# Layer norms' inverse roots, split remainders and whole splits moved from VectorE and ScalarE to GpSimd in a two-layer transformer kernel

### What is the reference?

```python
x = _layernorm(x + _L0_attn_ref(x, L0_attn_Wq, L0_attn_Wk, L0_attn_Wv, L0_attn_Wo), axis=-1)      # a0: rotary attention
x = _layernorm(x + _L0_xattn_ref(x, ctx_1024, ctx_1024), axis=-1)                                  # x0: causal, per-head slope bias
x = _layernorm(x + _L0_ffn_ref(...), axis=-1)                                                      # f0: 64 tokens chosen of each 512
x = _layernorm(x + _L1_attn_ref(...), axis=-1)                                                     # a1: attention with Gaussian bias
x = _layernorm(x + _L1_xattn_ref(ctx_1024, ctx_1024, x, mask_Bx1xSxS2_if1, ...), axis=-1)          # x1: masked cross attention
x = _layernorm(x + _L1_ffn_ref(...), axis=-1)                                                      # top 2 of 8 experts
```

```python
energy = jnp.einsum('nqhd,nkhd->nhqk', q, k)
energy = jnp.where(mask == 0, jnp.float32(-1e+20), energy)
attn = jax.nn.softmax(energy / np.sqrt(D), axis=3)
out = jnp.einsum('nhqk,nkhd->nqhd', attn, v).reshape(n, q_len, E)
return out @ Wo.T + bo
```

### What does the change do?

It changes where and in which steps some operations run, in four places:

- The layer norm of a0 and a1 (each chunk). Before, VectorE ran at step 41 the statistics, the aggregation and an inverse square root by three Newton rounds, then the offset. Now it runs the statistics at step 41 and the aggregation at step 42, and GpSimd at step 42 adds eps, negates the mean, raises to the power -0.5 and multiplies (four operations). ScalarE's normalisation of four tiles at step 43 becomes two tiles at 43 and two at 44.
- The first remainder of a0's splits (eight jobs) goes from VectorE to GpSimd, in the same or a neighbouring step.
- The split of x0's keys (four jobs) and of x0's query rows (four) was ScalarE, VectorE, ScalarE, GpSimd. Now all four operations are GpSimd's, one in each of four steps in a row.
- The split of x1's queries (four jobs) likewise, after ScalarE has copied the projection from PSUM into `rbuf` (`take`), which now is what frees bank 7.

```diff
     def source(self, n):
 
-        j = self.jobs[n]
-        return {"rope": self.g.fbuf[n % 2][:, :], "psum": self.g.bank[7][:, :], "sbuf": j["src"]}[j["kind"]]
+        return self.g.fbuf[n % 2][:, :]
...
-    def first_rest(self, dve, n):
-
-        dve.wait_ge(*self.s1_ready.at(n + 1))
-        after(dve, self.s3_ready, n - 1)
-        self.g.nc.vector.tensor_tensor(self.g.rbuf[n % 2][:, :], self.source(n), self.part(n, 0), ALU.subtract)\
+    def first_rest(self, pool, n):
+
+        pool.wait_ge(*self.s1_ready.at(n + 1))
+        after(pool, self.s3_ready, n - 1)
+        self.g.nc.gpsimd.tensor_tensor(self.g.rbuf[n % 2][:, :], self.source(n), self.part(n, 0), ALU.subtract)\
             .then_inc(self.r1_ready.sem, 1)
+
+    def take(self, act, n):
+
+        act.wait_ge(*self.projected.at(n + 1))
+        after(act, self.r1_ready, n)
+        self.g.nc.scalar.copy(self.g.rbuf[0][:, :], self.g.bank[7][:, :]).then_inc(self.taken.sem, 1)
+
+    def alone(self, pool, n, piece):
+
+        g, nc, j = self.g, self.g.nc, self.jobs[n]
+        source, rest = (g.rbuf[0][:, :] if j["kind"] == "psum" else j["src"]), g.rbuf[1][:, :]
+        s1, s2, s3 = (self.part(n, i) for i in range(3))
+        if piece == 0:
+            if j["kind"] == "psum":
+                pool.wait_ge(*self.taken.at(n + 1))
+            sem, before = self.written[n % NPARTS].at(self.writes(n - 1, n % NPARTS))
+            if before > 0:
+                pool.wait_ge(sem, before)
+            nc.gpsimd.tensor_copy(s1, source).then_inc(self.s1_ready.sem, 1)
+        if piece == 1:
+            pool.wait_ge(*self.s1_ready.at(n + 1))
+            nc.gpsimd.tensor_tensor(rest, source, s1, ALU.subtract).then_inc(self.r1_ready.sem, 1)
+        if piece == 2:
+            pool.wait_ge(*self.r1_ready.at(n + 1))
+            nc.gpsimd.tensor_copy(s2, rest).then_inc(self.s2_ready.sem, 1)
+        if piece == 3:
+            pool.wait_ge(*self.s2_ready.at(n + 1))
+            nc.gpsimd.tensor_tensor(s3, rest, s2, ALU.subtract).then_inc(self.s3_ready.sem, 1)
...
-    def norm(self, act, c):
+    def count(self, dve, c):
+
+        g, nc = self.g, self.g.nc
+        dve.wait_ge(*self.added.at(c + 1))
+        for i in range(TC):
+            last = nc.vector.bn_stats(g.stats[:, i, :], self.Y[c][:, i, :])
+        last.then_inc(self.counted.sem, 1)
+
+    def aggregate(self, dve, c):
+
+        g, nc = self.g, self.g.nc
+        dve.wait_ge(*self.counted.at(c + 1))
+        if c >= 1:
+            dve.wait_ge(*self.moments.at(c))
+        for i in range(TC):
+            last = nc.vector.bn_aggr(g.meanvar[:, i, :], g.stats[:, i, :])
+        last.then_inc(self.aggregated.sem, 1)
+
+    def root(self, pool, c):
+
+        g, nc = self.g, self.g.nc
+        n = slice(c % 2 * TC, c % 2 * TC + TC)
+        scale, offset = g.scale[c // 2][:, n], g.offset[c // 2][:, n]
+        pool.wait_ge(*self.aggregated.at(c + 1))
+        nc.gpsimd.tensor_scalar(scale, g.meanvar[:, 0:TC, 1], EPS, None, ALU.add).then_inc(self.rooted.sem, 1)
+        nc.gpsimd.tensor_scalar(offset, g.meanvar[:, 0:TC, 0], -1.0, None, ALU.mult).then_inc(self.rooted.sem, 1)
+        pool.wait_ge(*self.rooted.at(3 * c + 2))
+        nc.gpsimd.tensor_tensor(scale, scale, g.minus_half[:, :], ALU.pow).then_inc(self.rooted.sem, 1)
+        pool.wait_ge(*self.rooted.at(3 * c + 3))
+        nc.gpsimd.tensor_tensor(offset, offset, scale, ALU.mult).then_inc(self.moments.sem, 1)
+
+    def norm(self, act, c, tiles=range(TC)):
 
         g, nc = self.g, self.g.nc
         act.wait_ge(*self.moments.at(c // self.alone + 1))
-        for i in range(TC):
+        for i in tiles:
             n = c % 2 * TC + i
             last = nc.scalar.activation(g.X[:, c * TC + i, :], self.Y[c][:, i, :], ACT.Identity,
                                         scale=g.scale[c // 2][:, n:n + 1], bias=g.offset[c // 2][:, n:n + 1])
-        last.then_inc(self.normed.sem, 1)
+        if tiles[-1] == TC - 1:
+            last.then_inc(self.normed.sem, 1)
...
@@ -345,7 +347,7 @@
     def project_alone(self, pe, n):
         g, nc, j = self.g, self.g.nc, self.jobs[n]
-        bank = g.line.bank7(pe, self.r1_ready.at(n + 1))
+        bank = g.line.bank7(pe, self.taken.at(n + 1))
         nc.tensor.matmul(bank[:, :], j["w"][0], j["src"], start=True, stop=True).then_inc(self.projected.sem, 1)
     def rotate(self, dve, n):
@@ -2112,7 +2174,7 @@
         post_a1 = Post(g, "pa1", core_a1, g.w("a1_o"), bias=True, streamed=True)
         split_x1 = Split(g, [dict(kind="psum", w=[g.w("x1_q")], src=xt[c], to=rows_q[0], query=True)
-                                    for c in range(NC)], None, NC)
+                                    for c in range(NC)], None, NC, name="x1_query")
         core_x1 = Core(g, B, 2, bias="batch", extra=zeros)
         core_x1.sums = g.Y, depths.HN
         router = Router(g)
@@ -2355,13 +2417,6 @@
                         split_a0.copy_values(act, c)
                     if at == 5:
                         split_a0.second_part(act, 2 * c + 1)
-                for c in range(NC):
-                    if step == 24 + 4 * c:
-                        if c == 0:
-                            act.wait_ge(*ctxt_in.at(16))
-                        split_x0_keys.first_part(act, c)
-                    if step == 26 + 4 * c:
-                        split_x0_keys.second_part(act, c)
                 for i, at in enumerate((21, 29, 41, 51)):
                     if step == at:
                         mask.copy(act, i)
@@ -2369,14 +2424,10 @@
                     at = step - 16 * c
                     if at == 37:
                         post_a0.copy(act, c)
-                    if at == 43:
-                        post_a0.norm(act, c)
+                    if at in (43, 44):
+                        post_a0.norm(act, c, range(2 * at - 86, 2 * at - 84))
                     if at == 45:
                         post_a0.copy_x(act, c)
-                    if at == 46:
-                        split_x0.first_part(act, c)
-                    if at == 48:
-                        split_x0.second_part(act, c)
                 if step == 63:
                     act.wait_ge(*tables_in.at(16 * 19))
                 post_x0.run("scalar", act, step)
@@ -2398,14 +2449,12 @@
                     at = step - second_base - 16 * c
                     if at == 37:
                         post_a1.copy(act, c)
-                    if at == 43:
-                        post_a1.norm(act, c)
+                    if at in (43, 44):
+                        post_a1.norm(act, c, range(2 * at - 86, 2 * at - 84))
                     if at == 45:
                         post_a1.copy_x(act, c)
                     if at == 47:
-                        split_x1.first_part(act, c)
-                    if at == 49:
-                        split_x1.second_part(act, c)
+                        split_x1.take(act, c)
                 post_x1.run("scalar", act, step)
             line.scalar(act, second_line, side)
@@ -2418,8 +2467,6 @@
             dve.wait_ge(*first_in.at(48))
             split_a0.rotate(dve, 0)
             split_a0.rotate(dve, 1)
-            split_a0.first_rest(dve, 0)
-            split_a0.first_rest(dve, 1)
             def side(step):
                 for c in range(1, NC):
@@ -2427,25 +2474,20 @@
                     if at == 0:
                         split_a0.rotate(dve, 2 * c)
                     if at == 2:
-                        split_a0.first_rest(dve, 2 * c)
                         split_a0.rotate(dve, 2 * c + 1)
-                    if at == 5:
-                        split_a0.first_rest(dve, 2 * c + 1)
                 for n in range(8):
                     if step == (15 + n if n < 4 else 29 + n):
                         mask.make(dve, n)
                 for c in range(NC):
-                    if step == 25 + 4 * c:
-                        split_x0_keys.first_rest(dve, c)
                     at = step - 16 * c
                     if at == 39:
                         if c == 0:
                             dve.wait_ge(*x_in.at(16))
                         post_a0.add(dve, c)
                     if at == 41:
-                        post_a0.take_moments(dve, c)
-                    if at == 47:
-                        split_x0.first_rest(dve, c)
+                        post_a0.count(dve, c)
+                    if at == 42:
+                        post_a0.aggregate(dve, c)
                 if step == 63:
                     dve.wait_ge(*tables_in.at(16 * 19))
                 post_x0.run("vector", dve, step)
@@ -2470,9 +2512,9 @@
                     if at == 39:
                         post_a1.add(dve, c)
                     if at == 41:
-                        post_a1.take_moments(dve, c)
-                    if at == 47:
-                        split_x1.first_rest(dve, c)
+                        post_a1.count(dve, c)
+                    if at == 42:
```

(50 more changed lines are left out.)

### What does the profiler show before the change?

How to read it: one execution, slowest core, us unless ns; L and a number is a source line. 1 busy time by engine, 2 the same in 40 slices (tenths; PEclk the granted TensorE clock), 3 DMA queues, 4 the chain that set the end, 5 groups by cost and what they waited for, 6 DMA issues and landing times.

```text
span 996.8 us, 20675 instructions
## 1 busy us (share of the span) xinstructions
PE 774.1 (78%) x7086; PEld 419.5 (42%) x7109; DVE 629.3 (63%) x2024; ACT 507.8 (51%) x867; POOL 183.4 (18%) x313
## 2 busy tenths in 40 slices
PE   2687888898996646865749988798999827999950
PEld 1222333354443433434412323333334427999950
DVE  1587987666765823336358887877786354555566
ACT  1157876565565321413707766655666514666620
POOL 2232211111010110000501111110100051602324
PEclk8698998999998765756957998998999957999985
DMA  5475542321201123000622212211210331212212
GB/s 127 105 220 169 148 135 63 117 65 34 83 13 70 32 67 72 10 1 1 167 72 72 72 53 75 70 54 51 65 35 3 136 150 38 89 48 65 74 48 64
DMA packets 76074, 75.57 MB, mean 76 GB/s; under 512 B 21376, under 2 KB 65152, under 8 KB 75216
## 3 DMA queue, kind: packets, MB, share of 16 engines
q1 hardware_dynamic: 73504, 67.18, 23.8%
q0 software_dynamic: 2480, 7.21, 2.2%
HBM read 50.66 MB, written 23.13 MB: 74 GB/s over the span
## 4 chain that ended last, share of the span: by engine, by line
PE 62%; DVE 18%; issue 5%; ACT 5%; POOL 4%; DMA 4%; SPq 2%; POOLq 0%; ACTq 0%; DVEq 0%
PE PS L656 13%; PE PS L590 12%; PE PS L1813 8%; PE PS L607 8%; PE PS L670 4%; DVE MS L761 4%; PE PS L1823 4%; PE PS L597 2%; PE PS L326 2%; POOL experts_x L1724 1%; PE PS L1018 1%; DVE CX L778 1%; SPq L856 1%; DVE stats L907 1%; ACT X L1053 1%
## 5 line engine op out<-in xcount | busy, mean ns | idle before, releaser
L761 DVE TENSOR_REDUCE MS<-PS 128x2 f32<-128x512 f32 (+2 forms) x448 | 249.6, 592 | 125.5 <-PE PS L607 68.0
L719 ACT ACTIVATE BIG<-PS 128x1024 f32<-128x1024 f32 (+2 forms) x288 | 260.1, 907 | 92.0 <-PE PS L597 50.6
L590 PE MATMUL PS<-BIG 62*128 62x256 bf16 (+1 forms) x1088 | 203.1, 282 | 93.2 <-DVE MS L761 35.7
L597 PE MATMUL PS<-BIG 64*128 64x256 bf16 (+1 forms) x1088 | 188.4, 275 | 1.2 <-DMA BIG<-MT 1.2
L656 PE MATMUL PS<-BIG,VA 128*32 128x256 f32 (+1 forms) x2176 | 172.4, 390 | 1.2 <-ACT OT L712 1.2
L590 PEld LDWEIGHTS PS<-BIG 62*128 62x128 bf16 x1088 | 69.0, 96 | 230.8 <-issue 123.0
L712 ACT COPY OT<-PS 128x256 f32<-128x256 f32 (+1 forms) x144 | 51.8, 360 | 112.8 <-PE PS L656 112.8
L1813 PE MATMUL PS<-OT,VA 128*128 128x128 f32 x736 | 96.5, 278 | 0.4 <-ACT OT L1870 0.4
L1813 PEld LDWEIGHTS PS<-OT,VA 128*128 128x128 f32 x736 | 91.2, 195 | 0.6 <-ACT OT L1870 0.6
L825 POOL CAST MB<-MS 128x16 bf16<-128x16 f32 (+1 forms) x72 | 16.0, 223 | 373.5 <-DVE MS L761 192.3
L656 PEld LDWEIGHTS PS<-BIG,VA 128*32 128x32 f32 x2176 | 43.9, 110 | 75.0 <-issue 66.5
(11 more groups left out here) (227 smaller groups left out, 1049.4 us busy)
## 6 DMA issues: line engine op xcount, KB each, us to landing
rows_q<-parts SPq DMA_DIRECT2D x32, 192.0 KB, 2.1
rows_k<-parts SPq DMA_DIRECT2D x32, 192.0 KB, 2.1
BIG<-rows_q SPq DMA_DIRECT2D x64, 96.0 KB
BIG<-rows_k SPq DMA_DIRECT2D x64, 96.0 KB
BIG<-in_ex_w SPq DMA_DIRECT2D x3, 2048.0 KB, 12.1
BIG<-rows_q SPq DMA_DIRECT2D x64, 64.0 KB
BIG<-rows_k SPq DMA_DIRECT2D x64, 64.0 KB
OT<-experts_x SPq DMA_DIRECT2D x46, 64.0 KB, 1.8
```

The lines of the kernel that those rows point to most:

```text
L590: return nc.tensor.matmul(bank[:, first:first + kw], g.Q6[b.buf][rows, u, qt * P:(qt + 1) * P], g.K6[b.buf][rows, u, 0:kw], start=start, s ...
L597: return nc.tensor.matmul(g.bank[2 * (v % 2) + a][:, core.offset[kt]:core.offset[kt] + n], g.K6[b.buf][rows, v, kt * P:(kt + 1) * P], g.Q6 ...
L719: nc.scalar.activation(g.PT[v // 2 % 2][:, 2 * (v % 2):2 * (v % 2) + 2, 0:w], g.bank2[v % 2][:, :, 0:w], ACT.Exp, scale=SCALE).then_inc(se ...
L761: nc.vector.tensor_reduce(g.MS[:, 0:n, a, u], self.ring_bank["mx", step, a][:, 0:n * w] .rearrange("p (n k) -> p n k", n=n), axis=AX_X, op ...
```

### What were the times without the change?

| | value |
|---|---|
| median of three runs | 1004.26 us |
| time of the profiled execution | 998.64 us |
| its span | 996.8 us, mean granted TensorE clock 0.853 |
| PE busy | 774.1 us (78%) |
| mean of a maxima matmul (PE L590) | 0.282 us |
| DVE busy | 629.3 us (63%) |
| ACT busy | 507.8 us (51%) |
| POOL busy | 183.4 us (18%), 313 instructions |
| chain that ended last | PE 62%, DVE 18%, issue 5%, ACT 5%, POOL 4%, DMA 4% |

### What happened to the run time?

Run time went down by 3.1%.

The kernel after took 977.05 us (median of four runs, 972.38 to 979.79) against 1007.27 us of the kernel before beside it: a ratio of 0.9692, with an interval of 0.962 to 0.9763. That is 30 us less, inside the forecast range and 8 us more than the forecast sum. Medians are of all runs of a kernel, ratios of its fast runs alone: they leave out one run that fell in a slower state, of 990.32 us, of the kernel with a0's remainders on VectorE.

What follows compares the result with a forecast made beforehand. TensorE was taken to set the pace in the two long attention lines, stalling where VectorE falls behind on the two-bank maxima. Terms 18 + 2 + 4 - 2 = 22 us gave 982 us, range 970 to 996 us.

Steps and rivals of the forecast that it cites:

- the block, not the sum of work: Layer norms: VectorE's unbroken work starves TensorE, 24 to 30 us from norms alone; rival, total work removed, 12 to 17 us.
- The pauses: TensorE's waits on VectorE's maxima at the eight layer norms: three quarters of 24 us back, 18 us.
- The clock: TensorE's matmuls run slower after a norm's pause; fewer pauses give 2 us.
- The splits: Remainders leave VectorE and casts leave ScalarE; counts only in a0 and during the key splits, 4 us.
- lost at the start: At the kernel's very start two remainders on GpSimd become serial with the third parts: first rows some 2 us later.
- The way to the other side: GpSimd's power or queue too slow, each chunk and split costing 1 to 3 us: about 1015 us; slower, chance 0.04.

### Why was the prediction right, and where its terms were off?

**The main cause.** The kernel is 30 us faster because TensorE no longer stops at the eight layer norms of a0 and a1. Each norm kept VectorE from the maxima's reductions for 3.6 us in one block, and with only two banks between them TensorE stood still for up to 3.7 us. With the norms' part of the change alone the kernel took 981.65 us against 1006.26 before, 24.6 us of the 30. TensorE's waits on those reductions fell from 15.4 to 3.6 us at a0's norms and from 16.4 to 2.6 us at a1's, and with fewer pauses its granted clock stayed up. In the two stretches of time that hold the eight norms (a0's four, then a1's four), 29.4 us shorter together, TensorE was idle for 18.1 us less and busy for 11.3 us less.

**That it is the block, not the sum of work: right, and shown from both sides.** The splits' part of the change takes 20 operations of 0.68 us from VectorE and 20 casts from ScalarE, and alone it brought 1.8 us (0.9982, 0.995 to 1.0014). The norms cut in three pieces, with every operation still on VectorE, brought 16.1 us without taking any work away. That is rather more than half of what the norms' part brought (24.6 us); the rest came with the Newton rounds off VectorE. Cutting ScalarE's normalisation in two brought nothing: in one piece the kernel took 976.33 us.

**The pauses: 18 us forecast, and 18.1 us less idle time, partly by luck.** The prediction took three quarters of 24 us of waits for eight norms. The 24 were counted too low. The stretch from which it read the waits of the second attention line began behind the first norm of a1, and of the waits in it only one row, the masked reductions, was counted: 8.6 us instead of the 16.4 us that both rows give over four norms. Of 31.8 us, 25.6 went. But not all of that was won, because other waits took part of their place: in the two stretches of the kernel after TensorE waits 7.8 us on ScalarE and once 3.1 us on SyncE's DMA. The count that was too low and the waits that were left out cancelled. With the norms' part alone its idle time in the stretches fell by 14.7 us.

**The clock: right in kind, and the term that was most mis-sized.** After a pause the matmuls run slower for a while. These windows around one norm, of the kernel before and of the kernel after, have in their columns after the length the busy time and number of instructions of each engine, and then TensorE's granted clock as a share of full speed:

```profile
155.00:160.00 5.00, 1.27 (x14) 0.49 (x18) 4.38 (x24) 1.59 (x3) 0.00 (x0) 0.80 0.12 35
160.00:165.00 5.00, 5.00 (x36) 1.31 (x28) 2.79 (x5) 3.51 (x7) 1.03 (x3) 0.52 0.29 69
```

```profile
155.00:160.00 5.00, 4.06 (x52) 1.47 (x46) 4.76 (x13) 3.83 (x6) 0.00 (x0) 1.00 0.29 84
160.00:165.00 5.00, 4.47 (x52) 1.52 (x52) 4.39 (x12) 3.40 (x7) 2.62 (x7) 1.00 0.32 89
```

Before, TensorE is busy in all of the second window and gets through 36 matmuls at a granted 0.52, close to the lower of its two levels (1.2 of 2.4 GHz); after, it does 52 in 4.47 us at 1.00. The stretches of a0's and of a1's norms, of the kernel before and then of the kernel after, in the same columns:

```profile
124.67:246.53 121.86, 106.94 (x1171) 47.31 (x1172) 88.15 (x225) 76.56 (x132) 17.06 (x40) 0.93 0.29 84
577.74:709.45 131.71, 111.68 (x1091) 42.52 (x1100) 102.00 (x436) 81.82 (x131) 21.41 (x46) 0.92 0.21 57
```

```profile
127.26:238.06 110.80, 101.46 (x1167) 46.02 (x1160) 77.76 (x177) 73.31 (x124) 31.28 (x68) 0.98 0.32 93
565.98:679.40 113.42, 105.91 (x1100) 41.50 (x1100) 91.42 (x388) 79.66 (x127) 37.67 (x74) 1.00 0.23 66
```

TensorE's busy time in them fell from 218.63 to 207.37 us for nearly the same number of matmuls (2262 and 2267), while the granted clock rose. With the norms' part alone it fell by 10.5 us, and by 14.7 us of idle time beside it that makes 25.2 us, where the prediction had 18 of pauses and 2 of clock. So the norms were worth 5 us more than forecast, because the clock was worth about 8 us more and the idle time 3 us less. Its size is good to a few us only: the two other profiles with the norm in one block, the splits alone and the kernel before with its tables spread, have 220.8 and 222.6 us of busy time there.

**The splits: 4 us forecast, and 2 us lost at the start.** In sum 2 us, and 1.8 us measured. The parts differ. The gain is where ScalarE's and VectorE's work on x1's queries stood in a1's norms' stretch, 2.8 us. x0's splits are worth nothing that shows: put back, the kernel took 976.8 us, and 977.05 us with them on GpSimd. At the start the forecast had 2 us lost, and it was 1.3 to 1.7 us: from the second rotation to the first maxima matmul it is 18.4 us with the remainders in one row with the third parts on GpSimd, and 17.1 us with them on VectorE; by the means of all profiles the difference is 1.7 us.

GpSimd's remainder took 1.15 to 1.16 us where VectorE's took 0.68, and its cast 0.61 us, as ScalarE's. The Trainium skill, page "GPSIMD Engine Reference", section "Engine selection", says that GpSimd is about twice as slow for operations of two inputs and roughly at line rate for one; the trace agrees, with 1.7 times and no difference.

**What the prediction did not see: part of the gain was taken back by SyncE's queue.** SyncE issued 19 loads of constant tables in three steps, most of them 0.43 us, in front of the small DMA that carries the rows of maxima. In the kernel before TensorE had no wait for that DMA. With the block of a0's first norm gone, it waited 3.1 us there in one profile and 5.5 in another. With one table load per step the kernel took 970.0 us beside 976.96, and the same edit on the kernel before gave 0.9992. So the net result came near the forecast because a gain larger than forecast met a loss that was not in it: with the loads spread three sets of runs took 968.85, 969.35 and 970.0 us, at the lower end of the range of 970 to 996 us or just outside it. The Trainium skill, page "Trainium Kernel Development and Optimization", section "Key Constraints", says that issuing DMAs from several engines only saves the sequencer's issue time; it is just this time that was short here. No run here issued them from another engine.

**The way to the other side: real, and near.** GpSimd's power operation takes 1.04 us for 128x4 values. Done three times it cost 17.5 us over the kernel after, 2.2 us a norm where the two more took 2.0 us, so the normalisation has no slack behind the root. The prediction's 0.04 for slower rested on that operation's time, which no row before the change showed; the runs say that 2 us more eats more than half of the gain.

**Open.** Whether VectorE could take the power itself, which would tell the shorter root from the other engine, was not run. That it is the ring of two banks which lets a block of 3.6 us through to TensorE is read from the waits; no run had more banks. What the Newton rounds off VectorE add to the cut is measured, but shorter pieces, less work and an earlier root are not told apart. The time of a0's six later remainders stays below what the runs resolve.

### What carries over to other kernels?

Look for the longest unbroken block of side work on the engine that feeds the bottleneck, and compare it with what the buffers between them hold: eight blocks of 3.6 us, each with 2.3 us of small dependent operations in it, mattered more here than 13.6 us of remainders that lay spread over the steps. Price a pause of TensorE above its length: here 11.3 of 29.4 us were matmuls that no longer ran at a lower granted clock. Cut the block first, and move what is latency rather than throughput to an engine that sits idle, but check that the reader's queue stands idle too, since one late result stops everything behind it. After such a gain look at the queues that were just in time before, the DMA issues above all; here one load per step instead of five to seven gave another 7 to 8 us, and with 968.85 to 970.0 us the best kernels of this study.

### What did the runs show of the hardware?

- GpSimd's power of two operands took 1.04 us for 128x4 values, its addition or product of the same size 0.20 to 0.24 us.
- A chain of dependent VectorE operations on 128x4 values advances by 0.20 us each, though each is busy for 0.16 us: the twelve from the eps to the offset are 2.3 us.
- SyncE's issue of one table load took 0.43 us in most cases, for 4 KB as for 256 KB, and up to 1.56 us in a few; six row loads took 2.17 us.
- The stage between the two lines, with the same instructions, took between 273.2 and 286.3 us in the profiles of these kernels; from 420 to 530 us the granted clock was 0.62 in the slowest. Differences under some 5 us in the whole time of one run say little here. Stretches between landmarks repeat better: a1's norms took 113.4 us in seven of the profiles. a0's are less steady, 110.8 and 114.3 us in two profiles of the same kernel, with the wait on SyncE's DMA at 3.1 and 5.5 us.
